# Products with v for two key tiles in odd slots, units in new places

**Trace summary.** One profiled execution on the slowest core, in us unless ns is written; L12 is line 12 of the kernel. 1 busy time (PEld: TensorE's weight loads), 2 busy tenths in 40 slices (PEclk: granted clock), 3 DMA queues, 4 the chain that ended last, 5 costly groups with the idle time before them and its releaser, 6 DMA issues.

```text
span 1095.1 us, 16576 instructions
## 1 busy us (share of the span) xinstructions
PE 1044.6 (95%) x5694; PEld 451.7 (41%) x5694; DVE 856.3 (78%) x1204; ACT 753.1 (69%) x1442; POOL 605.9 (55%) x648
## 2 busy tenths in 40 slices
PE   7579999999999999999999999999999999998986
PEld 5233333444444444444444444444444444432333
DVE  6596767788788878878887878788887888788756
ACT  2157777777677777777777777777777777776661
POOL 2271444739285574829567582947658293853141
PEclk9689999999999999999999999999999999999998
DMA  4312042323324243332324322341433233243011
GB/s 140 112 60 77 12 137 60 109 68 107 100 69 124 75 117 62 107 96 82 117 68 131 83 84 86 97 120 51 136 79 98 72 107 88 57 130 89 21 50 39
DMA packets 95078, 96.24 MB, mean 88 GB/s; under 512 B 15251, under 2 KB 90899, under 8 KB 94995
## 3 DMA queue, kind: packets, MB, share of 16 engines
q1 hardware_dynamic: 91682, 92.31, 29.4%
q10 hardware_dynamic: 3312, 2.89, 0.9%
HBM read 27.00 MB, written 8.88 MB: 33 GB/s over the span
## 4 chain that ended last, share of the span: by engine, by line
PE 88%; DVE 5%; DMA 2%; POOL 2%; ACT 1%; issue 1%; SPq 1%; DVEq 0%; POOLq 0%; ACTq 0%
PE y_acc L1197 22%; PE scoresT L1164 20%; PE scores L1179 19%; PE shared L1148 11%; PE shared L1139 10%; PE shared L1109 2%; DVE rowmax L872 1%; PE shared L1105 1%; PE shared L1132 1%; DMA yT<-recips 1%; PE scores L1252 1%; DMA xn<-in_L_attn_x_dram 1%; PE scores L1085 0%; ACT parts L585 0%; POOL xn L470 0%
## 5 line engine op out<-in xcount | busy, mean ns | idle before, releaser
L872 DVE TENSOR_REDUCE rowmax<-scores 128x2 f32<-128x1024 f32 x512 | 616.0, 1218 | 151.4 <-PE scores L1179 149.1
L640 ACT ACTIVATE probs<-scoresT 128x512 f32<-128x512 f32 x1024 | 595.8, 603 | 150.9 <-PE scoresT L1164 135.4
L1164 PE MATMUL scoresT<-q_stack,k_stack 98*128 98x512 bf16 x1024 | 389.3, 383 | 10.2 <-ACT probs L640 5.3
L1179 PE MATMUL scores<-k_stack,q_stack 96*128 96x512 bf16 x1024 | 307.9, 382 | 7.3 <-DVE rowmax L872 7.3
L1197 PE MATMUL y_acc<-probs,v_ones 128*17 128x512 f32 x2016 | 266.1, 600 | 0.0
L1164 PEld LDWEIGHTS scoresT<-q_stack,k_stack 98*128 98x128 bf16 x1024 | 98.4, 97 | 212.7 <-ACT probs L640 141.7
L1179 PEld LDWEIGHTS scores<-k_stack,q_stack 96*128 96x128 bf16 x1024 | 98.8, 99 | 113.2 <-DVE rowmax L872 18.0
L523 POOL TENSOR_TENSOR f<-x,f 128x1024 f32<-128x1024 f32 x14 | 33.4, 2386 | 154.6 <-DVE f L855 154.6
L624 ACT ACTIVATE qk<-shared,bqk 128x256 f32<-128x256 f32 x120 | 57.2, 477 | 76.7 <-PE shared L1139 76.7
L509 POOL TENSOR_SCALAR f<-f,f_inv 128x256 f32<-128x256 f32 x56 | 25.9, 482 | 119.4 <-DVE f_inv L940 119.4
L533 POOL TENSOR_TENSOR parts<-qk,cos_sb 128x512 f32<-128x512 f32 x30 | 50.2, 1673 | 54.5 <-ACT qk L624 54.5
(11 more groups left out here) (161 smaller groups left out, 951.7 us busy)
## 6 DMA issues: line engine op xcount, KB each, us to landing
q_stack<-parts SPq DMA_DIRECT2D x192, 128.0 KB
k_stack<-parts SPq DMA_DIRECT2D x186, 128.0 KB
xn<-in_L_attn_x_dram SPq DMA_DIRECT2D x16, 512.0 KB, 4.1
y_raw<-y_quad SPq DMA_DIRECT2D x120, 64.0 KB
yT<-recips SPq DMA_DIRECT2D x30, 256.0 KB
x<-in_L_attn_x_dram SPq DMA_DIRECT2D x15, 512.0 KB, 4.3
out_dram<-f SPq DMA_DIRECT2D x14, 512.0 KB, 5.2
q_stack<-maxparts SPq DMA_DIRECT2D x128, 4.0 KB, 2.6
```

Of the source, the lines that this page charges most:

```text
L640: nc.scalar.activation(probs[:, h % 8, kt, :], scoresT[kt % 2][:, :], ACT.Exp, scale=SCALE).then_inc(exp_done, 1)
L872: nc.vector.tensor_reduce(rowmax[:, g % 2, col:col + 2], scores[pair][:, :, :], AX.X, ALU.max).then_inc(rowmax_done, 1)
L1164: nc.tensor.matmul(scoresT[kt % 2][:, :], k_stack[:, b % 2, h, kt * P:(kt + 1) * P], q_stack[:, b % 2, h, :], start=True, stop=True).then_ ...
L1179: last = nc.tensor.matmul(scores[pair][:, u, :], q_stack[0:ROWS, b % 2, h, qt * P:(qt + 1) * P], k_stack[0:ROWS, b % 2, h, :], start=True, ...
```

**Starting point.**

| | before |
|---|---|
| median of 3 runs | 1096.16 us (1093.98 to 1096.23) |
| profiled execution, span | 1096.93 us, 1095.1 us |
| TensorE busy | 1044.6 us (95%) |
| VectorE busy | 856.3 us (78%) |
| ScalarE busy | 753.1 us (69%) |
| GpSimd busy | 605.9 us (55%) |
| products with v, L1197 | 2016 instructions, 266.1 us busy |
| chain that ended last, PE y_acc L1197 | 22% of the span |

**Reference program.**

```python
x = x + attn(layernorm(x))          # attn: q, k, v, rope(q, k), softmax(q k^T / 4) v, then wo
x = x + ffn(layernorm(x))           # ffn: rows and rhs rounded to int8 steps of their absmax,
                                    # multiplied, and scaled back
```

**Modification.** A quad's four groups of products with v are done two at a time, in every second (odd) slot, from one slot later on; the even slots have none. The third position C goes, and the units are laid out anew: most q, k, v and wo units into even slots, or at the end of odd ones. Both casts of a part stand behind the second exponential of an odd slot. The copy of a quad's sum moves to the slot after its last products, in front of the third exponential. The rotation of q comes a slot earlier (-21) and the final sum a slot later (45).

```diff
-LOAD_X, LN1_STATS, LN1_APPLY = -37, -34, -30
-ROPE_Q, ROPE_K = -20, -17
-TAKE_PART = ((-17, -14), (-13, -12))
+LOAD_X, LN1_STATS, LN1_APPLY = -37, -33, -30
+ROPE_Q, ROPE_K = -21, -18
+TAKE_PART = ((-17, -15), (-13, -11))
...
-FINAL_ADD, STORE = 44, 45
+FINAL_ADD, STORE = 45, 46
...
-    [("xT", 0, -25, A), ("xT", 1, -25, E)]
-    + [("q", 0, -24, E), ("q", 1, -22, A), ("q", 2, -21, A), ("q", 3, -20, E)]
-    + [("k", n, -19 + n, E) for n in range(4)]
-    + [("v", n, -13 + n, E) for n in range(4)]
+    [("xT", 0, -26, E), ("xT", 1, -25, E)]
+    + [("q", 0, -24, A), ("q", 1, -24, E), ("q", 2, -22, A), ("q", 3, -21, E)]
+    + [("k", 0, -20, A), ("k", 1, -19, E), ("k", 2, -18, A), ("k", 3, -18, E)]
+    + [("v", 0, -12, A), ("v", 1, -12, E), ("v", 2, -11, E), ("v", 3, -10, A)]
     + [("maxT", g, 4 * g - 3, A) for g in range(QUADS)]
-    + [("wo", 0, 33, E), ("wo", 1, 34, A), ("wo", 2, 34, E), ("wo", 3, 35, A)]
-    + [("xqT", 0, 41, E), ("ffn", 0, 42, E), ("ffn", 1, 43, E)]
+    + [("wo", 0, 32, E), ("wo", 1, 33, E), ("wo", 2, 34, A), ("wo", 3, 34, E)]
+    + [("xqT", 0, 41, E), ("ffn", 0, 42, E), ("ffn", 1, 44, E)]
...
 # ScalarE
             def slot(s):
                 exp(s, 0)
-                if s % 4 == 0:
-                    unit(s - 1, E)
                 exp(s, 1)
+                move_products(s)
+                take_parts(s, 0)
+                take_parts(s, 1)
                 unit(s, A)
-                take_parts(s, 0)
                 exp(s, 2)
...
-                unit(s, C)
-                take_parts(s, 1)
                 exp(s, 3)
-                if s % 4 == 3:
-                    move_products(s)
-                else:
-                    unit(s, E)
+                unit(s, E)
...
 # TensorE
-            def products_with_v(s, late):
-                g, kt, offset = quad_step(s)
+            def products_with_v(s):
+                g, first, offset = quad_step(s)
                 b = batch_at(s, offset)
-                if b is None or late != (kt == 0):
+                if b is None or s % 2 == 0:
                     return
...
-                for j in range(4):
-                    h = 4 * g + j
-                    last = nc.tensor.matmul(y_acc[LANE * j:LANE * j + VW, :], v_ones[:, b % 2, kt, h, :],
-                                            probs[:, h % 8, kt, :], start=(kt == 0), stop=(kt == TT - 1))
+                for kt in (first, first + 1):
+                    for j in range(4):
+                        h = 4 * g + j
+                        last = nc.tensor.matmul(y_acc[LANE * j:LANE * j + VW, :], v_ones[:, b % 2, kt, h, :],
+                                                probs[:, h % 8, kt, :], start=(kt == 0), stop=(kt == TT - 1))
...
                 transposed_scores(s, 1)
-                products_with_v(s, False)
+                products_with_v(s)
                 unit(s, A)
-                if s % 4 == 0:
+                if s % 2 == 0 and UNIT_AT.get((s, A)) is None:
                     row_scores(s, 1)
                     transposed_scores(s, 2)
                 else:
                     transposed_scores(s, 2)
                     row_scores(s, 1)
-                products_with_v(s, True)
-                unit(s, C)
                 transposed_scores(s, 3)
                 unit(s, E)
```

More of the change, by code:

```diff
@@ L33 @@
 ROPE_BASE = 10000.0
-LOAD_X, LN1_STATS, LN1_APPLY = -37, -34, -30
-ROPE_Q, ROPE_K = -20, -17
-TAKE_PART = ((-17, -14), (-13, -12))
-REST = ((-15, -13), (-12, -12))
-STACK = ((-14, -13), (-12, -11), (-10, -10))
+LOAD_X, LN1_STATS, LN1_APPLY = -37, -33, -30
+ROPE_Q, ROPE_K = -21, -18
+TAKE_PART = ((-17, -15), (-13, -11))
+REST = ((-16, -13), (-12, -11))
+STACK = ((-15, -14), (-12, -10), (-11, -9))
 ROWMAX = -7
-GATHER, RECIP, PUT, SPREAD = (13, 20), (15, 23), (17, 24), (22, 25)
-SCALE_Y = 28
+GATHER, RECIP, PUT, SPREAD = (14, 21), (16, 24), (18, 25), (23, 26)
+SCALE_Y = 29
 PUT_MAX = -2
-LOAD_RES, ADD_BO = 29, 30
-LN2_REUSE, LN2_FIRST, LN2_SECOND, LN2_APPLY = 33, 34, 35, 36
+LOAD_RES, ADD_BO = 30, 31
+LN2_REUSE, LN2_FIRST, LN2_SECOND, LN2_APPLY = 32, 33, 35, 36
 QUANT_MAX, QUANT_ROUND = 39, 40
-FINAL_ADD, STORE = 44, 45
+FINAL_ADD, STORE = 45, 46
 AHEAD = ("xT", "q", "k", "v")
-A, C, E = range(3)
+A, E = range(2)
 UNITS = (
-    [("xT", 0, -25, A), ("xT", 1, -25, E)]
-    + [("q", 0, -24, E), ("q", 1, -22, A), ("q", 2, -21, A), ("q", 3, -20, E)]
-    + [("k", n, -19 + n, E) for n in range(4)]
-    + [("v", n, -13 + n, E) for n in range(4)]
+    [("xT", 0, -26, E), ("xT", 1, -25, E)]
+    + [("q", 0, -24, A), ("q", 1, -24, E), ("q", 2, -22, A), ("q", 3, -21, E)]
+    + [("k", 0, -20, A), ("k", 1, -19, E), ("k", 2, -18, A), ("k", 3, -18, E)]
+    + [("v", 0, -12, A), ("v", 1, -12, E), ("v", 2, -11, E), ("v", 3, -10, A)]
     + [("maxT", g, 4 * g - 3, A) for g in range(QUADS)]
-    + [("wo", 0, 33, E), ("wo", 1, 34, A), ("wo", 2, 34, E), ("wo", 3, 35, A)]
-    + [("xqT", 0, 41, E), ("ffn", 0, 42, E), ("ffn", 1, 43, E)]
+    + [("wo", 0, 32, E), ("wo", 1, 33, E), ("wo", 2, 34, A), ("wo", 3, 34, E)]
+    + [("xqT", 0, 41, E), ("ffn", 0, 42, E), ("ffn", 1, 44, E)]
 )
-RHS_UNITS = [("rhs", 0, 1, E), ("rhs", 1, 3, A), ("rhs", 2, 9, C)]
+RHS_UNITS = [("rhs", 0, 1, E), ("rhs", 1, 3, E), ("rhs", 2, 9, E)]
 LAST = B - 1
-NEXT_TO_LAST = {SCALE_Y: 26, LOAD_RES: 12, ADD_BO: 15, LN2_REUSE: 27, LN2_FIRST: 28, LN2_SECOND: 29, LN2_APPLY: 30}
+NEXT_TO_LAST = {SCALE_Y: 27, LOAD_RES: 13, ADD_BO: 17, LN2_REUSE: 27, LN2_FIRST: 28, LN2_SECOND: 29, LN2_APPLY: 30}
 NEXT_TO_LAST_WO = [(28, A), (28, E), (29, A), (29, E)]
 IN_LAST = {LOAD_RES: 12, ADD_BO: 13}
+SECOND_TO_LAST = {44: 43, FINAL_ADD: 44, STORE: 45}
 FIRST, END = LOAD_X + 16, 16 * B
@@ L75, in place @@
 def place(b, offset):
+    if b == LAST - 2:
+        offset = SECOND_TO_LAST.get(offset, offset)
     if b == LAST - 1:
@@ L121, in quad_step @@
 def quad_step(slot):
-    g, kt = divmod((slot - 4) % 16, 4)
-    return g, kt, 4 * g + 4 + kt
+    g, pair = divmod((slot - 5) % 16 // 2, 2)
+    return g, 2 * pair, 4 * g + 5 + 2 * pair
 def build(nc, x, wq, bq, wk, bk, wv, bv, wo, bo, rhs, cos, sin, recips, out):
@@ L661, in move_products @@
                 for g in range(QUADS):
-                    b = batch_at(s, 4 * g + 7)
-                    if b is not None and s < END - 1:
+                    b = batch_at(s, 4 * g + 8)
+                    if b is not None:
                         wait(act, pv_done, 4 * b + g + 1)
@@ L946, in slot @@
                 row_maxima(s, 1)
-                unit(s, C)
+                unit(s, E)
                 ln1_sums_of(s, 1)
-                unit(s, E)
+                quant_scale(batch_at(s, QUANT_MAX))
                 normalise_y(s)
-                quant_scale(batch_at(s, QUANT_MAX))
                 ln2_reuse(s)
@@ L978, in _ @@
                     scale_last(0, 0, 0, TT)
-                if s == 16 * LAST + 12:
+                if s == 16 * LAST + 13:
                     invert_last(1, 0, 0, TT)
@@ L1181, in row_scores @@
                 last.then_inc(scores_full, 1)
-            def products_with_v(s, late):
-                g, kt, offset = quad_step(s)
+            def products_with_v(s):
+                g, first, offset = quad_step(s)
                 b = batch_at(s, offset)
-                if b is None or late != (kt == 0):
+                if b is None or s % 2 == 0:
                     return
-                if kt < 2:
-                    wait(pe, exp_done, 64 * b + 16 * (g + 1) - (TT - 1 if kt == 0 else 0))
-                if kt == 0:
+                if first == 0:
+                    wait(pe, exp_done, 64 * b + 16 * (g + 1))
                     wait(pe, y_moved, 4 * b + g)
-                for j in range(4):
-                    h = 4 * g + j
-                    last = nc.tensor.matmul(y_acc[LANE * j:LANE * j + VW, :], v_ones[:, b % 2, kt, h, :],
-                                            probs[:, h % 8, kt, :], start=(kt == 0), stop=(kt == TT - 1))
-                if kt == TT - 1:
+                for kt in (first, first + 1):
[3 more added lines that the diff above has]
+                                                probs[:, h % 8, kt, :], start=(kt == 0), stop=(kt == TT - 1))
+                if first == 2:
                     last.then_inc(pv_done, 1)
@@ L1262, in _ @@
                     spread_last(0, 0, 0, TT)
-                if s == 16 * LAST + 12:
+                if s == 16 * LAST + 13:
                     turn_last(1, 0, 0, TT)
-                if s == 16 * LAST + 13:
-                    spread_last(1, 0, 0, TT)
                 if s == 16 * LAST + 14:
                     wo_last(0, 0)
+                    spread_last(1, 0, 0, TT)
             turn_last(2, 0, 0, TT)
```

**Forecast.** The prediction took TensorE to bound the kernel where the change acts: 1096 us less 28 us for the pairs is 1068 us, plus about 6 us for unevenness gives 1074 us, range 1062 to 1090 us.

**Effect.** The kernel now needs 0.89% more time.

The changed kernel takes 1104.76 us (median of 4 runs, 1103.37 to 1106.35) against 1096.20 us for the kernel before, measured alongside: ratio 1.0089, with a 95% interval of 1.0075 to 1.0102.

What follows compares the result with a forecast made beforehand.

Steps and rivals of the forecast that it cites:

- TensorE bounds the kernel: Mid-run, TensorE is busy without a break while VectorE and ScalarE mostly wait for scores; shortening its row shortens the time.
- A pair saves 0.22 us: On TensorE, a group directly behind another saves 0.09 us late start and 0.13 us filling and draining; 126 pairs, 28 us.
- The little more that was hoped for: Units that stood behind products, such as wo's with 0.96 us, now mostly stand elsewhere; a possible small extra gain, no size.
- The unevenness: Even slots with one unit and a quad's sum copy on ScalarE may hold TensorE: 0.4 us per sequence, about 6 us.
- Slower if the score buffers don't bridge the long products: Every even slot waits 0.3 us, 38 us against 28 us saved: 1106 us; slower by over 0.2% was given 0.09.

**Why the prediction was wrong.**

The forecast was 1074 us; the kernel took 1104.76 us, slower and not faster.

- **TensorE bounds the kernel, so what shortens its own row of instructions shortens the time, until another engine holds it.** True of the kernel before, where TensorE was busy for 399.8 of the 400 us from 400 to 800 us; in the changed kernel it is 390.7 us. That the other engines had room was read from their waits for scores (VectorE stood idle for 51.8 us of these 400 us before its row maxima). Such waits do not say at which point of a slot an engine is late.
- **A pair saves 0.22 us, 126 pairs 28 us.** Right. A pair takes 1.94 us where two groups took 2.16 us, each without the 0.22 us of the score product ahead of it, and the products with v are busy for 24 us less. The little more that was hoped for from units no longer behind products did not come: the steps behind q, k, v and wo units exceed their shortest, 0.86 us, by 0.8 us per sequence in the kernel before and by 0.9 us in the changed one.
- **The unevenness costs 0.4 us per sequence, 6 us in all, where ScalarE has a copy in a slot with only one unit; most even slots have two units and are long enough.** This is the step that failed: the term was about six times too small and mostly put on the wrong engine. The new waits come to about 2.3 us per sequence (1.76 us saved, and a sequence still grew from 63.05 to 63.62 us), some 35 us in all. ScalarE's part, late exponentials in slots 0 and 4, is 0.6 us per sequence. The rest is VectorE emptying the one shared PSUM bank late, and the longest of these waits lies between the two units of an even slot: the prediction looked at the length of such a slot, not at what must happen between its units.
- **Slower if the score buffers don't bridge the long products and every even slot waits 0.3 us: 1106 us.** The time comes close to that by coincidence. Of the eight even slots of a sequence only two wait noticeably for their scores, 0.6 us together and not 2.4 us; the larger part is the shared bank, which the forecast did not look at.

The main cause is that VectorE empties the one shared bank too late for TensorE's next unit. In the kernel before products with v, about 1 us for a group, stood between a unit and the next in 146 of 229 cases (320 to 900 us), and v's first two units started 3.72 us after one another. In the changed kernel the even slots hold no products and up to two units, and products stand between a unit and the next in only 72 of 227 cases. The same two units of v stand in one slot, 1.74 us apart where nothing waits (measured with the order on VectorE changed, below) and 2.62 us as they are. VectorE, idle for 1.59 us during the pair just ahead, has its row maxima to catch up with first. With the row maxima cut from 1.22 to 0.69 us and nothing else touched, the changed kernel fell by 38.7 us to 1066.02 us, while the kernel before, cut in the same way, fell by only about 8 us to 1087.18 us. Per sequence the first gained 2.10 us and the second 0.15 us, and the difference of 1.95 us matches what TensorE had lost ahead of units of v, wo and q (0.9 + 0.6 + 0.5 us).

With the short maxima the change is worth 21.2 us; at full length it loses 8.6 us. The 7 us missing from 28 us fit the waits for exponentials, 0.6 us x 15 = 9 us, which the shorter maxima left in place. No run took these away, so this last share is argued and not shown.

The largest single piece is one order on VectorE. The kernel before moves v's first unit out of the bank, then takes the second half of the statistics of the second normalisation. The changed kernel puts the statistics first (1.07 us, from 524.65 to 525.72 us, where the next row maximum starts), and v's second unit waits. With the statistics (and the normalisation that uses them) one slot later the kernel took 1092.54 us, 12.2 us less, and 0.3% below the kernel before. That alone is more than the 8.6 us of the slowdown.

The Trainium skill says in "TensorE: Matmul & The Clock Gate", section "Architectural detail: the array is 16× 32×32, not 1× 128×128", that VectorE works its queue strictly first in, first out. The trace agrees: the move of v, whose data was there from about 525.7 us (the product started at 524.68 us and ran 1.03 us), starts at 526.83 us, behind the statistics and a row maximum that the program has ahead of it.

The Trainium skill says in "TensorEngine Tiling (Array Packing)", section "Key Properties", that a change of tiling mode drains TensorE. The trace agrees as far as it goes: a group of products with v (four lanes) between score products costs 0.22 us more than one directly behind another such group. The drain itself stands in no row.

Three other runs did not give a faster kernel, and they narrow the cause down less. With the second row scores moved ahead of the pair, so that VectorE had work during it, the kernel took 1130.78 us: TensorE no longer waited for the move of v, but 26.5 us for exponentials and 18.7 us for the bank behind the maxima. With the pairs in the old slots of units, rotation and casts it took 1148.84 us; there ScalarE stood for some 36 us at casts whose input GpSimd had not rotated yet. With single products in the new slots it took 1126.22 us, with waits for exponentials (13.0 us) and for the copy of a quad's sum (10.9 us). So the pairs and the new places are not two costs that can be added up.

**What to carry to other kernels.**

Where several engines take turns over one buffer, a saving on the busiest engine is worth its full size only if the buffer is emptied in time: for each unit that reuses the bank, add up what the emptying engine has ahead of the move in its own program order since the bank was filled, and compare it with what the first engine does in between. Work that pads that distance looks like overhead in one place and hides a wait in another: here it was the products with v between two units. A cheap test is to shorten the suspected engine's work and time both kernels: what the changed one gains beyond the other is an estimate of its new wait (here 38.7 us against about 8 us).

**What was not expected of the hardware.**

Shortening VectorE's row maxima from 1024 to 512 elements per partition took them from 1.22 to 0.69 us, not to half, so about 0.15 us of each does not shrink with its length (2 x 0.685 - 1.216 us). A wait can also cost a little more than its length: in the changed kernel v's unit took 0.96 us to the next start after waiting (527.30 to 528.26 us), and with the statistics one slot later it took 0.86 us without a wait (524.22 to 525.08 us). The wait is not the only thing that does this: a unit directly behind products with v takes 0.96 us as well (515.32 to 516.28 us in the kernel before).
